# Eight layers in one program: scan products through diagonal weights, and half of four add-and-norms inside the layer in front of them

## The chip, the cores and the metric

One core of one Trainium2 chip runs the whole program in one launch. The metric is device microseconds of an execution. The kernel before has a median of 2374.55 us over 3 runs (2372.98 to 2376.62). Engines are called TensorE (PE; PEld are its weight loads), VectorE (DVE), ScalarE (ACT), GpSimd (POOL) and SP (SyncE, which here issues transfers).

## The reference

The stream x has 1024 tokens (4 sequences of 256) by 512 channels. Eight layers are applied to it, each as `x = x + layernorm(layer(layernorm(x)))`, all in float32: a grouped-query attention (32 heads of 128), an int8 feed-forward (`(x@G * x@U) @ D`), a selective scan, a linear layer whose weights come from 4-bit or 8-bit tables, a mixer that lets the 32 heads of one token attend to each other, a linear layer with routed low-rank parts (LoRA), a latent attention (32 heads) and a mixture of experts (16, top 2, and a shared one). The scan is, for each channel d and state n of 16:

```
dt = softplus(dt_in @ dt_proj + b);  dA = exp(dt * A[d,n])
h[t] = dA[t] * h[t-1] + dt[t,d] * x[t,d] * B[t,n];   y[t,d] = sum_n h[t,d,n] * C[t,n] + D[d] * x[t,d]
```

## The kernel before, in words

Every layer and every add-and-norm between two layers is a block of its own; a block ends with a barrier of all engines. Within a block each engine has its own instruction list, written out by hand, and the engines meet by semaphores. A float32 product is done as three matmuls on a high and a low part (`split_matmul`, L102), hence the many `_hi` and `_lo` names.

**`add_and_norm` (L111)**, the seam between two layers, holds 8 tiles of 128 tokens. ScalarE takes the root of the branch's variance (L226), VectorE inverts it and forms the shift (L175, L177), ScalarE applies both to the 8 branch tiles (L229), VectorE adds each to the stream (L198) and takes its sums (L185), then, for each half of 4 tiles, aggregates (L210), ScalarE takes the root (L235), VectorE inverts (L177 again), ScalarE normalises (L239), TensorE transposes (L264), ScalarE copies the high part (L245) and VectorE forms the low part (L216), from which the next layer starts. The next layer's `early` part runs in the same block on SP, GpSimd and ScalarE: its first transfers and the splitting of its weights.

**`selective_scan` (L1134)** has channels on the partitions and tokens along the row. 128 units are 4 passes (2 halves of 512 tokens by 2 pairs of channel chunks) of 32 (16 states by the 2 chunks). For a pair of units TensorE spreads one row of B and one of C over the partitions (L1219, L1226). VectorE multiplies dt*x by the B row in a PSUM bank (L1453, the drive) and scans with the decay that ScalarE made (L1461; decay L1344). ScalarE copies the C row (L1316), GpSimd multiplies the state by it (L1360), TensorE adds the 16 states up in a bank (L1262). Drives, decays and states go through rings of 2 to 4 buffers. The next pass's softplus (pieces L1285 to L1301, placed by `ACT_AT`, L1151), dt and dt*x (`DVE_AT`, L1155) and the last pass's output (L1210 to L1239, read at L1435) stand at fixed steps of the pass.

**`int8_ffn` (L828)** does 2 halves of tokens in 11 steps each on TensorE, then 4 down products per half. GpSimd casts the down weights (L879); beside it `TableBuild` (L978) makes the weights of the table layer: VectorE picks (L1079), ScalarE copies leaves (L1092), GpSimd reorders what comes back from a transfer (`in_order`, L1060), at steps 6, 9, 12 and 15.

**`head_mixer` (L1582)** works tile by tile; its result tile is copied by ScalarE at L1749. **`routed_lora` (L1884)** ends each tile on VectorE at L1999. **`latent_attention` (L2028)** runs 128 units (head by sequence) of 3.09 us, each a chain over all engines three units deep (scores L2249 and L2250, maximum L2421, exp L2324, transposes L2261, probabilities copied L2333, value and output products up to L2281); GpSimd works on queries and scores (L2367, L2373). `moe_ffn_early` (L2459) issues on SP the gate weights, 4 tiles of shared weights through 2 buffers (the third and fourth wait, L2491, for GpSimd's splitting, L2499 and L2501) and then 16 transfers of 512 KB of expert weights (L2493). The sums of a layer's branch (`branch_stats`, L92) are taken inside the layer already, tile by tile.

## Time and profile before

The profiled execution took 2376.27 us; its span, from the first to the last record, is 2374.5. Over the span PE is busy 84%, DVE 61%, ACT 48%, POOL 36%. A row of the table is a stretch of the span, with each engine's busy time in it and the TensorE clock that was granted, as a share of 2.4 GHz.

| stretch, us | what | PE | DVE | ACT | POOL | clock |
|---|---|---|---|---|---|---|
| 0-798 | attention | 723 | 353 | 454 | 281 | .98 |
| 798-960 | seam, int8 layer | 135 | 81 | 72 | 48 | .93 |
| 960-980 | seam | 7.4 | 16.6 | 16.5 | 3.3 | .50 |
| 980-1270 | scan | 209 | 264 | 167 | 187 | .90 |
| 1270-1290 | seam | 7.4 | 15.7 | 17.6 | 0 | .50 |
| 1290-1320 | table linear | 26.7 | 17.4 | 2.7 | 0 | .93 |
| 1320-1534 | head mixer | 175 | 157 | 43 | 28 | .89 |
| 1534-1559 | seam | 7.4 | 19.9 | 17.8 | 7.7 | .59 |
| 1559-1604 | LoRA | 41.7 | 13.8 | 4.2 | 0 | .92 |
| 1604-1626 | seam | 7.3 | 16.5 | 17.6 | 0 | .60 |
| 1626-2118 | latent attention | 461 | 389 | 265 | 228 | .95 |
| 2118-2146 | seam | 7.4 | 22.0 | 18.0 | 11.3 | .60 |
| 2146-2231 | router, shared expert | 77.7 | 18 | 18 | 37 | .96 |
| 2231-2363 | routed experts | 100 | 55 | 27 | 17 | .87 |

The rest, 2363 to 2374.5, is the last seam. Where one engine's busy time comes near the length of its stretch it bounds that stretch; in the seams no engine does, they wait for each other.

### The profile page before, as it was taken

What the parts mean: (1) busy time and instruction counts of PE and PEld (TensorE: products, weight loads), DVE (VectorE), ACT (ScalarE), POOL (GpSimd) and SP (SyncE); (2) the same over time, 40 slices, a digit from 0 to 9 for tenths busy, and PEclk for the clock granted to TensorE, in tenths of its full rate; (3) what the DMA queues carried; (4) which work ended last, traced back from release to release, by engine and by line L of the source; (5) the groups of instructions that cost most, each with busy time, mean ns of one, the idle gap of its engine ahead of it and who ended that gap; (6) DMA issues with size and microseconds to landing.
All of it is one profiled execution on the core that took longest, in us unless ns stands there. A gap on an engine that the chain in (4) does not pass through costs nothing. (4 is left out here: it accounts for less than half of the span.)

```text
span 2374.5 us, 33531 instructions
## 1 busy us (share of the span) xinstructions
PE 1985.9 (84%) x10955; PEld 1502.8 (63%) x10955; DVE 1445.8 (61%) x3347; ACT 1149.0 (48%) x3024; POOL 847.5 (36%) x701
## 2 busy tenths in 40 slices
PE   6899999999998589667775599786699999968992
PEld 5688878878876468423224466454478878756771
DVE  3344444444445562798996778645499898973135
ACT  3555655655656552566644401223266666652221
POOL 4533343252330042276661201101255555543202
PEclk8999999999999899698897799886799999988996
DMA  2100010010000410000000140005200000014485
GB/s 93 45 19 28 18 45 27 19 45 27 19 18 1 152 45 10 6 1 1 0 1 23 57 153 2 20 6 220 65 1 1 1 1 2 1 48 185 135 251 169
DMA packets 38687, 116.37 MB, mean 49 GB/s; under 512 B 5698, under 2 KB 6722, under 8 KB 34034
## 3 DMA queue, kind: packets, MB, share of 16 engines
q1 hardware_dynamic: 35956, 105.84, 12.9%
q0 software_dynamic: 2560, 8.39, 1.1%
q8 instruction: 90, 1.47, 0.3%
q14 instruction: 81, 0.66, 0.1%
HBM read 90.62 MB, written 23.59 MB: 48 GB/s over the span
## 5 line engine op out<-in xcount | busy, mean ns | idle before, releaser
L746 DVE TENSOR_TENSOR gqa_out_t_lo<-bank,gqa_out_t_hi 128x256 fp32r<-128x256 f32 x128 | 54.3, 424 | 306.7 <-ACT gqa_out_t_hi L648 306.7
L1262 PE MATMUL bank<-ssm_read_out,ident 128*128 128x512 f32 x256 | 154.6, 695 | 66.5 <-POOL ssm_read_out L1360 55.7
L1360 POOL TENSOR_TENSOR ssm_read_out<-ssm_state,ssm_c_row 128x512 f32<-128x512 f32 x128 | 167.5, 1309 | 95.4 <-DVE ssm_state L1461 91.9
L634 ACT ACTIVATE gqa_scores<-gqa_scores,gqa_denominators 128x128 f32<-128x128 f32 (+1 forms) x256 | 102.6, 448 | 148.8 <-DVE gqa_denominators L738 148.8
L264 PE MATMUL bank<-ident,branch 128*128 128x128 f32 x256 | 56.8, 408 | 126.6 <-ACT branch L239 126.4
L1461 DVE TENSOR_TENSOR_SCAN ssm_state<-ssm_decay,bank 128x512 f32<-128x512 f32 x128 | 155.1, 1212 | 2.3 <-ACT ssm_decay L1344 1.6
L405 POOL TENSOR_TENSOR gqa_q_sq<-gqa_q_t 128x512 f32<-128x512 f32 x64 | 66.7, 1042 | 248.1 <-ACT gqa_q_t L603 245.4
L2367 POOL TENSOR_TENSOR mla_queries_t<-mla_queries_t,mla_rotated 64x256 f32<-64x256 f32 x128 | 92.7, 725 | 165.4 <-DVE mla_rotated L2412 165.4
L264 PEld LDWEIGHTS bank<-ident,branch 128*128 128x128 f32 x256 | 49.4, 216 | 134.2 <-ACT branch L239 123.5
L1262 PEld LDWEIGHTS bank<-ssm_read_out,ident 128*128 128x128 f32 x256 | 44.4, 206 | 142.0 <-POOL ssm_read_out L1360 119.9
L2281 PE MATMUL bank<-mla_w_value_out,mla_out_t 128*128 128x512 f32 x256 | 130.7, 594 | 0.0
L409 POOL TENSOR_TENSOR gqa_q_sq_lo<-gqa_q_sq,gqa_q_sq_hi 128x512 fp32r<-128x512 f32 x64 | 83.8, 1309 | 128.3 <-DVE gqa_q_sq_hi L707 128.3
L2373 POOL TENSOR_SCALAR mla_scores<-mla_scores,mla_denominators 128x256 f32<-128x256 f32 x128 | 118.6, 927 | 24.0 <-POOL mla_queries_t L2367 22.5
L2333 ACT ACTIVATE mla_probs_t<-bank 128x384 f32<-128x384 f32 x128 | 62.8, 490 | 126.1 <-PE bank L2261 126.0
L641 ACT ACTIVATE gqa_probs_t<-bank 128x384 f32<-128x384 f32 x128 | 62.1, 485 | 123.6 <-PE bank L534 123.6
L2324 ACT ACTIVATE mla_scores<-mla_scores,mla_neg_max 128x128 f32<-128x128 f32 (+1 forms) x256 | 112.8, 444 | 11.5 <-DVE mla_neg_max L2421 11.5
L625 ACT ACTIVATE gqa_scores<-gqa_scores,gqa_neg_max 128x128 f32<-128x128 f32 (+1 forms) x256 | 113.6, 446 | 5.8 <-DVE gqa_neg_max L732 2.0
L107 PE MATMUL bank<-x_hi,gqa_w_qkv_hi 128*128 128x512 f32 x256 | 110.9, 433 | 0.5 <-ACT gqa_vals L590 0.5
L107 PE MATMUL bank<-gqa_wo_hi,gqa_out_t_hi 128*128 128x512 f32 x256 | 107.3, 419 | 1.7 <-DVE gqa_out_t_lo L746 0.9
L541 PE MATMUL bank<-gqa_probs_t,gqa_vals 128*128 128x256 f32 x256 | 78.4, 388 | 28.5 <-DVE gqa_out_t_lo L746 28.4
L107 PE MATMUL bank<-gqa_wo_hi,gqa_out_t_lo 128*128 128x512 f32 x256 | 101.7, 397 | 0.0
L107 PE MATMUL bank<-gqa_wo_lo,gqa_out_t_hi 128*128 128x512 f32 x256 | 100.9, 394 | 0.0
(430 smaller groups left out, 6430.5 us busy)
## 6 DMA issues: line engine op xcount, KB each, us to landing
gqa_weights<-in_Wqkv SPq DMA_DIRECT2D x8, 1536.0 KB, 6.5
gqa_weights<-in_Wo SPq DMA_DIRECT2D x8, 1024.0 KB, 5.0
moe_experts<-in_w SPq DMA_DIRECT2D x16, 512.0 KB, 10.9
moe_by_slot<-mix_zero SPq DMA_DIRECT2D x31, 256.0 KB, 4.6
moe_tile_rows<-moe_by_slot SPq DMA_DIRECT2D x31, 256.0 KB, 3.7
moe_tile_down<-in_down SPq DMA_DIRECT2D x31, 256.0 KB, 3.1
moe_results<-moe_tile_out SPq DMA_DIRECT2D x31, 256.0 KB, 3.4
mla_w_out<-in_w_out SPq DMA_DIRECT2D x4, 1024.0 KB, 6.4
```

The costliest lines, as they stand in the source:

```text
L107: ins = nc.tensor.matmul(out, lhs[i], rhs[j], start=start and n == 0, stop=stop and last)
L264: ins = nc.tensor.transpose(bank[t % 8][:, k * P:(k + 1) * P], tmp[:, t, k * P:(k + 1) * P], ident[:])
L409: nc.gpsimd.tensor_tensor(q_sq_lo[:, n % 2, :], q_sq[:], q_sq_hi[:, n % 2, :].bitcast(FP32), ALU.subtract).then_inc(S["q_sq"], 1)
L625: ins = nc.scalar.activation(sc[:, u % 3, lo:hi], sc[:, u % 3, lo:hi], ACT.Exp, bias=nmax[:, u % 3, i:i + 1], accum_out=den[:, u % 3, i:i ...
L634: ins = nc.scalar.activation(p, p, ACT.Copy, scale=den[:, u % 3, i:i + 1])
L1262: nc.tensor.matmul(bank[Y + i][:], ident[:], hc[:, u % READS, :], start=(n == 0), stop=(n == STATES - 1)).then_inc(S["y_mm"], 1)
L1360: nc.gpsimd.tensor_tensor(hc[:, u % READS, :], hs[:, u % SCANS, :], c_row[:, (u // 2) % CS, :], ALU.mult).then_inc(S["read"], 1)
L1461: nc.vector.tensor_tensor_scan(hs[:, v % SCANS, :], da[:, v % DECAYS, :], bank[DRIVE + v % 2][:], 0.0, ALU.mult, ALU.add).then_inc(S["scan ...
L2281: nc.tensor.matmul(bank[6 + t][:], o_t[:, j % 2, t * P:(t + 1) * P], wvo[:, pair, :], start=(pair == 0), stop=(pair == PAIRS - 1)).then_in ...
L2324: ins = nc.scalar.activation(sc[:, u % RING, lo:hi], sc[:, u % RING, lo:hi], ACT.Exp, bias=nmax[:, u % RING, i:i + 1], scale=-1.0, accum_o ...
L2367: nc.gpsimd.tensor_tensor(out, out, rot[L:P, i % 2, :], ALU.add).then_inc(S["q_add"], 1)
L2373: nc.gpsimd.tensor_scalar(p, p, den[:, u % RING, 1:2], None, ALU.mult).then_inc(S["scaled"], 1)
```

## The change

A class `FirstPart` does, inside the layer in front, for the first 4 of 8 tiles, all that `add_and_norm` did for them up to the normalising. Its steps are placed by lists: in the int8 layer beside the steps of the second half and its down products, in the mixer and the LoRA layer at the last tiles, in the latent attention in units 103 to 121. `add_and_norm` then skips these for four of the seams (`EARLY_NORMS`). In the scan the drives of the first chunk of each pair come, for the second half of the tokens, from four matmuls of dt*x, transposed, with diagonals of B, 128 tokens each; ScalarE fills the 64 diagonals in the first half, and two softplus pieces come together. In the int8 layer the reorderings stand at steps 6, 11, 14 and 17, and the table's picks and leaves are spread over 10 turns. SP's waiting transfers of shared weights and the 16 of experts are issued in the experts' own block (`load_rest`, the transfers of experts among it). A column of ones shrinks to 128 x 1, and the epsilon and the norms' small tensors are made once. A line of "..." stands for what is left out.

```diff
+EARLY_NORMS = (2, 5, 6, 7)
+PART = NT // 2
+def devs_by(n):
+    return sum(2 if m in EARLY_NORMS else 1 for m in range(1, n + 1))
+def invert_dev(chip, dve, dev, mv, shift, tiles):
+    chip.norm_ticks += 1
+    chip.nc.vector.reciprocal(dev[:, tiles], dev[:, tiles]).then_inc(chip.norm_sems["dve"], 1)
+    dve.wait_ge(chip.norm_sems["dve"], chip.norm_ticks)
+    return chip.nc.vector.scalar_tensor_tensor(out=shift[:, tiles], in0=mv[:, tiles, 0], scalar=-1.0, in1=dev[:, tiles],
+                                               op0=ALU.mult, op1=ALU.mult)
+class FirstPart:
+    def __init__(self, chip, layer):
+        self.chip, self.n = chip, layer + 1
+        self.tiles = slice(0, PART)
+    def on_vector(self, dve, step):
+        chip, nc, s, n, tiles = self.chip, self.chip.nc, self.chip.norm_sems, self.n, self.tiles
+        if step == 0:
+            dve.wait_ge(s["branch_dev"], devs_by(n) - 1)
+            invert_dev(chip, dve, chip.bdev, chip.mean_var, chip.bshift, tiles).then_inc(s["shift"], 1)
+        elif step <= PART:
+            t = step - 1
+            dve.wait_ge(s["applied"], NT * (n - 1) + t + 1)
+            chip.norm_ticks += 1
+            nc.vector.tensor_tensor(chip.stream[:, t, :], chip.stream[:, t, :], chip.branch[:, t, :],
+                                    ALU.add).then_inc(s["dve"], 1)
+            dve.wait_ge(s["dve"], chip.norm_ticks)
+            chip.norm_ticks += 1
+            nc.vector.bn_stats(chip.stream_stats[:, t, :], chip.stream[:, t, :]).then_inc(s["dve"], 1)
+        elif step == PART + 1:
+            dve.wait_ge(s["dve"], chip.norm_ticks)
+            for t in range(PART):
+                nc.vector.bn_aggr(chip.smv[:, t, :], chip.stream_stats[:, t, :]).then_inc(s["stream_stats"], 1)
+        else:
+            dve.wait_ge(s["stream_dev"], 2 * n + 1)
+            invert_dev(chip, dve, chip.sdev, chip.smv, chip.sshift, tiles).then_inc(s["inverse"], 1)
+    def on_scalar(self, act, step):
+        chip, nc, s, n, tiles = self.chip, self.chip.nc, self.chip.norm_sems, self.n, self.tiles
+        if step == 0:
+            act.wait_ge(s["branch_stats"], NT * (n - 1) + PART)
+            nc.scalar.activation(chip.bdev[:, tiles], chip.mean_var[:, tiles, 1], ACT.Sqrt, bias=chip.eps[:]).then_inc(
+                s["branch_dev"], 1)
+        elif step <= PART:
+            t = step - 1
+            if t == 0:
+                act.wait_ge(s["shift"], devs_by(n) - 1)
+            nc.scalar.activation(chip.branch[:, t, :], chip.branch[:, t, :], ACT.Identity, bias=chip.bshift[:, t:t + 1],
+                                 scale=chip.bdev[:, t:t + 1]).then_inc(s["applied"], 1)
+        elif step == PART + 1:
+            act.wait_ge(s["stream_stats"], NT * n + PART)
+            nc.scalar.activation(chip.sdev[:, tiles], chip.smv[:, tiles, 1], ACT.Sqrt, bias=chip.eps[:]).then_inc(
+                s["stream_dev"], 1)
+        else:
+            t = step - PART - 2
+            if t == 0:
+                act.wait_ge(s["inverse"], 2 * n + 1)
+            nc.scalar.activation(chip.branch[:, t, :], chip.stream[:, t, :], ACT.Identity, bias=chip.sshift[:, t:t + 1],
+                                 scale=chip.sdev[:, t:t + 1]).then_inc(s["tile_ready"], 1)
+    VECTOR_STEPS, SCALAR_STEPS = PART + 3, 2 * PART + 2
...
+        bmv, smv, stats = chip.mean_var, chip.smv, chip.stream_stats
+        bdev, bshift, sdev, sshift, eps = chip.bdev, chip.bshift, chip.sdev, chip.sshift, chip.eps
...
+        left = slice(PART if half_done else 0, NT)
...
+                dve.wait_ge(s["branch_dev"], devs_by(n))
+                invert_dev(chip, dve, bdev, bmv, bshift, left).then_inc(s["shift"], 1)
+            for part in range(half_done, 2):
...
+                for t in range(left.start, NT):
+                    nc.scalar.activation(tmp[:, t, :], branch[:, t, :], ACT.Identity, bias=bshift[:, t:t + 1],
+                                         scale=bdev[:, t:t + 1]).then_inc(s["applied"], 1)
             if not last:
                 for part in range(2):
-                    normalise(part)
+                    if part or not half_done:
+                        normalise(part)
                     if early:
...
+    norm = FirstPart(chip, 1)
+    IN_ORDER_AT = (6, IC, IC + 3, IC + 6)
+    NORM_SCALAR_AT = {0: (0,), 1: (1, 2), 2: (3, 4), 5: (5,), 6: (6, 7), 7: (8, 9)}
+    NORM_VECTOR_AT = {1: (0,), 2: (1, 2), 3: (3,), 4: (4, 5), 6: (6,)}
...
-                if n >= 6 and n - 6 < 4 * KC and (n - 6) % 3 == 0 and (n - 6) // 3 < KC:
-                    table.in_order(pool, (n - 6) // 3)
+                if n in IN_ORDER_AT:
+                    table.in_order(pool, IN_ORDER_AT.index(n))
...
+                for step in NORM_SCALAR_AT.get(n - IC, ()):
+                    norm.on_scalar(act, step)
                 if n == 0:
                     act.wait_ge(S["u_cast"], KC)
-                if n < IC:
+                if n < table.LAST - 1:
                     table.leaves(act, n + 1)
                 if n == IC - 1:
-                    for turn in range(IC + 1, TURNS + 1):
-                        table.leaves(act, turn)
+                    table.leaves(act, table.LAST)
...
+                for step in NORM_VECTOR_AT.get(n - IC, ()):
+                    norm.on_vector(dve, step)
                 if n == 0:
                     dve.wait_ge(S["g_cast"], KC)
                     table.find_bits(dve)
-                if n < IC:
+                if n < table.LAST - 1:
                     table.picks(dve, n + 1)
                 if n == IC - 1:
-                    for turn in range(IC + 1, TURNS + 1):
-                        table.picks(dve, turn)
+                    table.picks(dve, table.LAST)
...
+    LAST = 10
...
               13: ("minus", 0), 14: ("exp", 1), 15: ("out", 0), 16: ("plus", 1), 17: ("minus", 1), 18: ("out", 1),
-              19: ("ln", 0), 20: ("ln", 1)}
+              20: ("ln", 0)}
     POOL_AT = {11: ("fix", 0), 13: ("fixed", 0), 17: ("fix", 1), 19: ("fixed", 1)}
-    DVE_AT = {22: ("dt", 0), 24: ("dt", 1), 28: ("dtx", 0), 30: ("dtx", 1)}
+    DVE_AT = {22: ("dt", 0), 23: ("dtx", 0), 25: ("dt", 1), 29: ("dtx", 1)}
...
-        xp_dt = sb("xp_dt", [RANK, TOKENS])
+        xp_dt = sb("xp_dt_and_b", [RANK + STATES, TOKENS])
+        b_t = sb("b_t", [P, HALF // P, RANK + STATES])
+        diag = sb("b_diagonal", [P, STATES, HALF // P, P])
+        dtx_t = sb("dt_x_t", [P, 2, HALF // P, P])
...
+        DTX_T_AT = 28
+        FIRST_BY_PE = UNITS // 2
+        def drives(u):
+            return u + 1 if u < FIRST_BY_PE else FIRST_BY_PE + (u - FIRST_BY_PE + 1) // 2
...
+            def turn_b():
+                pe.wait_ge(S["xp_dt"], 2)
+                for b in range(HALF // P):
+                    at = HALF + b * P
+                    ins = nc.tensor.transpose(bank[DRIVE][:, b * 32:(b + 1) * 32], xp_dt[:, at:at + P],
+                                              ident[0:32, 0:32])
+                ins.then_inc(S["b_tr"], 1)
+            def turn_dtx(q):
+                pe.wait_ge(S["dtx"], 2 * q + 1)
+                pe.wait_ge(S["y_copied"], 2 * (q - 1))
+                for b in range(HALF // P):
+                    ins = nc.tensor.transpose(bank[Z][:, b * P:(b + 1) * P], dtx[:, q % 2, 0, b * P:(b + 1) * P], ident[:])
+                ins.then_inc(S["dtx_tr"], 1)
+            def drive(v):
+                q, r = divmod(v, PER_PAIR)
+                n = r // 2
+                pe.wait_ge(S["dtx_t"], q - 1)
+                pe.wait_ge(S["diag"], n + 1)
+                pe.wait_ge(S["scan"], v - 1)
+                for b in range(HALF // P):
+                    ins = nc.tensor.matmul(bank[DRIVE][:, b * P:(b + 1) * P], dtx_t[:, q % 2, b, :],
+                                           diag[:, n, b, :], start=True, stop=True)
+                ins.then_inc(S["pe_drive"], 1)
...
                 if j < 2:
                     pe.wait_ge(S["xp_lo"], j + 1)
                 else:
-                    pe.wait_ge(S["drive"], 2 * (j - 1))
+                    pe.wait_ge(S["drive"], drives(2 * j - 3))
...
+            def add_up(u):
+                q, r = divmod(u, PER_PAIR)
+                n, i = divmod(r, 2)
+                if q and n == 0:
+                    pe.wait_ge(S["y"], 2 * (q - 1) + i + 1)
+                pe.wait_ge(S["read"], u + 1)
+                nc.tensor.matmul(bank[Y + i][:], ident[:], hc[:, u % READS, :], start=(n == 0),
+                                 stop=(n == STATES - 1)).then_inc(S["y_mm"], 1)
             for u in range(UNITS):
                 q, r = divmod(u, PER_PAIR)
-                n, i = divmod(r, 2)
+                i = r % 2
+                if r == DTX_T_AT and 2 <= q + 1 < PAIRS:
+                    turn_dtx(q + 1)
+                if i == 0 and FIRST_BY_PE <= u + 2 < UNITS:
+                    drive(u + 2)
                 if i == 0 and u // 2 + 2 < UNITS // 2:
                     rows(u // 2 + 2)
                 kind, half_pair = PE_AT.get(r, (None, None))
...
                     step_in(q + 1, half_pair)
                 if kind == "out" and q:
                     out(q - 1, half_pair)
-                if q and n == 0:
-                    pe.wait_ge(S["y"], 2 * (q - 1) + i + 1)
-                pe.wait_ge(S["read"], u + 1)
-                nc.tensor.matmul(bank[Y + i][:], ident[:], hc[:, u % READS, :], start=(n == 0),
-                                 stop=(n == STATES - 1)).then_inc(S["y_mm"], 1)
+                if u:
+                    add_up(u - 1)
+            add_up(UNITS - 1)
...
+            def spread_b(n):
+                for b in range(HALF // P):
+                    ins = nc.scalar.activation(diag[:, n, b, :], ident[:], ACT.Copy,
+                                               scale=b_t[:, b, RANK + n:RANK + n + 1])
+                ins.then_inc(S["diag"], 1)
+            def copy_dtx(q):
+                act.wait_ge(S["dtx_tr"], q - 1)
+                nc.scalar.activation(dtx_t[:, q % 2], by_block(bank[Z][:]), ACT.Copy).then_inc(S["dtx_t"], 1)
...
+                if r == DTX_T_AT + 1 and 2 <= q + 1 < PAIRS:
+                    copy_dtx(q + 1)
                 kind, half_pair = ACT_AT.get(r, (None, None))
                 if kind == "out":
                     if q:
                         out(q - 1, half_pair)
                 elif kind and q + 1 < PAIRS:
                     soften(kind, q + 1, half_pair)
+                    if kind == "ln":
+                        soften("ln", q + 1, 1)
...
+                if i and q < 2 and n % 2:
+                    spread_b(STATES // 2 * q + n // 2)
...
-                if u < UNITS:
+                if u < UNITS and (r % 2 or u < FIRST_BY_PE):
                     i = r % 2
                     dve.wait_ge(S["b_mm"], u // 2 + 1)
                     if r < 2:
                         dve.wait_ge(S["dtx"], 2 * q + i + 1)
+                    if u == 0:
+                        dve.wait_ge(S["b_t"], 1)
                     if u >= 2:
                         dve.wait_ge(S["scan"], u - 1)
-                    nc.vector.tensor_tensor(bank[DRIVE + u % 2][:], dtx[:, q % 2, i, :], bank[B + (u // 2) % 2][:],
+                    nc.vector.tensor_tensor(bank[DRIVE + i][:], dtx[:, q % 2, i, :], bank[B + (u // 2) % 2][:],
...
-                    dve.wait_ge(S["drive"], v + 1)
+                    if v >= FIRST_BY_PE and v % 2 == 0:
+                        dve.wait_ge(S["pe_drive"], (v - FIRST_BY_PE) // 2 + 1)
+                    else:
+                        dve.wait_ge(S["drive"], drives(v))
...
+    norm = FirstPart(chip, 4)
+    NORM_SCALAR_AT = {8: range(PART + 1), 9: range(PART + 1, norm.SCALAR_STEPS)}
+    NORM_VECTOR_AFTER = {4: range(PART + 2), 5: (PART + 2,)}
...
+                for step in NORM_SCALAR_AT.get(t, ()):
+                    norm.on_scalar(act, step)
...
+    norm = FirstPart(chip, 5)
+    NORM_VECTOR_AFTER = {4: (0, 1), 5: (2, 3), 6: (4, 5, 6)}
...
+            for step in range(norm.SCALAR_STEPS):
+                norm.on_scalar(act, step)
...
+    norm = FirstPart(chip, 6)
+    NORM_SCALAR_AT = dict(zip((103, 105, 106, 107, 108, 116, 118, 119, 120, 121), range(norm.SCALAR_STEPS)))
+    NORM_VECTOR_AT = dict(zip((104, 106, 107, 108, 109, 111, 117), range(norm.VECTOR_STEPS)))
...
+                    if u in NORM_VECTOR_AT:
+                        norm.on_vector(dve, NORM_VECTOR_AT[u])
...
+    def load_rest(sp):
         for n in range(2, SC):
             sp.wait_ge(S["w_lo"], n - 1)
             sp.dma_start(stage[:, n % 2], d["w7"][n]).then_inc(S[f"w{n}"], 16)
         for e in range(E):
             sp.dma_start(experts[:, e], d["w7"][SC + e][:, 0:GU]).then_inc(S["experts"], 16)
...
+            @block.sync
+            def _(sp):
+                load_rest(sp)
...
-            ones = sb("ones", [P, P])
+            ones = sb("ones", [P, 1])
```

## Rows read from the trace of the kernel before

**Rows 1.** VectorE's timeline, scan, third pass (start, us, engine, line, op, out<-in)
```profile
1161.23 0.70 DVE L1453 TENSOR_TENSOR bank<-ssm_dt_x,bank 128x512 f32<-128x512 f32 x1
...
1163.15 0.70 DVE L1453 TENSOR_TENSOR bank<-ssm_dt_x,bank 128x512 f32<-128x512 f32 x1
```

**Rows 2.** part 5 of the page, the scans (busy, mean ns, idle before)
```profile
L1461 DVE TENSOR_TENSOR_SCAN ssm_state<-ssm_decay,bank 128x512 f32<-128x512 f32 x128 | 155.1, 1212 | 2.3 <-ACT ssm_decay L1344 1.6
```

**Rows 3.** TensorE's timeline, scan: adding and row matmuls
```profile
1209.38 1.88 PE L1262 MATMUL bank<-ssm_read_out,ident 128*128 128x512 f32 x4
...
1211.56 1.02 PE L1262 MATMUL bank<-ssm_read_out,ident 128*128 128x512 f32 x2
```

**Rows 4.** timelines of VectorE and TensorE, seam before the scan
```profile
962.84 0.69 DVE L185 BATCH_NORM_STATS2 norm_stats<-stream 128x6 f32<-128x512 f32 x1
...
967.71 0.16 DVE L177 SCALAR_TENSOR_TENSOR norm_stream_shift<-norm_stream_mean_var,norm_stream_dev 128x4 f32<-128x4 f32 x1
...
973.51 0.16 DVE L177 SCALAR_TENSOR_TENSOR norm_stream_shift<-norm_stream_mean_var,norm_stream_dev 128x4 f32<-128x4 f32 x1
...
979.94 0.74 PE L107 MATMUL bank<-x_hi,ssm_x_proj_hi 128*112 128x512 f32 x1 [1.69 <-PEq L121]
```

**Rows 5.** timelines of GpSimd, VectorE and SP's queue, seam before experts
```profile
2125.12 3.74 POOL L2501 TENSOR_TENSOR moe_shared_lo<-moe_shared_in,moe_shared_hi 128x1536 fp32r<-128x1536 f32 x1
...
2130.89 3.77 POOL L2501 TENSOR_TENSOR moe_shared_lo<-moe_shared_in,moe_shared_hi 128x1536 fp32r<-128x1536 f32 x1
...
2138.45 0.16 DVE L177 SCALAR_TENSOR_TENSOR norm_stream_shift<-norm_stream_mean_var,norm_stream_dev 128x4 f32<-128x4 f32 x1
...
2140.03 5.91 SPq L2493 DMA_DIRECT2D moe_experts<-in_w  x7
...
2146.69 1.40 DVE L2698 TENSOR_TENSOR moe_gate_w_lo<-moe_gate_w,moe_gate_w_hi 128x64 fp32r<-128x64 f32 x1
```

**Rows 6.** timelines of ScalarE and VectorE, latent attention
```profile
2090.70 0.49 ACT L2333 ACTIVATE mla_probs_t<-bank 128x384 f32<-128x384 f32 x1 [1.05 <-PE bank L2261]
...
2092.87 0.29 DVE L2421 CUSTOM_DVE_ANT_0 mla_scores<-bank,mla_causal 128x128 f32<-128x128 f32 x1 [0.21 <-PE bank L2250]
```

**Rows 7.** timelines of GpSimd and TensorE, end of the int8 layer
```profile
868.14 1.06 POOL L1060 COPY branch<-ffn_up_int 128x512 f32<-128x512 f32 x1 [1.30 <-DMA lut_table_weights<-branch]
...
873.30 0.80 PE L107 MATMUL bank<-ffn_down_w,ffn_hidden_hi 128*128 128x512 f32 x1 [5.07 <-POOL ffn_down_w L879]
```

**Rows 8.** TensorE's timeline, latent attention: 128 and 256 columns
```profile
1801.09 0.38 PE L2249 MATMUL bank<-mla_keys_t,mla_queries_t 128*128 128x128 f32 x2
...
1801.31 0.60 PE L2250 MATMUL bank<-mla_keys_t,mla_queries_t 128*128 128x256 f32 x2
```

**Rows 9.** L2249's weight loads (ns min/median/max, first, last start, forms)
```profile
L2249 PEld LDWEIGHTS bank<-mla_keys_t,mla_queries_t x256: 186/190/331, 1710.2 to 2103.8; 128*128 128x128 f32 x128
```

**Rows 10.** windows at two borders (length, TensorE busy, clock, DMA, GB/s)
```profile
1132.00:1145.00 13.00, 9.53 (x13) 0.61 0.00 1
1203.00:1209.00 6.00, 3.59 (x5) 0.72 0.01 3
```

**Rows 11.** ScalarE's timeline: a table load, a 128-column activation
```profile
1163.95 1.28 ACT L1301 ACT_TABLE_LOAD   x1
...
2102.84 0.39 ACT L2324 ACTIVATE mla_scores<-mla_scores,mla_neg_max 128x128 f32<-128x128 f32 x1
```

**Rows 12.** timelines of ScalarE, GpSimd and VectorE, mixer's end, its seam
```profile
1532.72 0.60 ACT L1749 ACTIVATE branch<-bank 128x512 f32<-128x512 f32 x1 [4.27 <-PE bank L1706]
...
1542.03 4.83 POOL L1879 TENSOR_TENSOR lora_w_lo<-lora_w,lora_w_hi 128x2048 fp32r<-128x2048 f32 x1
...
1544.55 2.33 DVE L177 SCALAR_TENSOR_TENSOR norm_stream_shift<-norm_stream_mean_var,norm_stream_dev 128x4 f32<-128x4 f32 x1
...
1552.52 0.16 DVE L177 SCALAR_TENSOR_TENSOR norm_stream_shift<-norm_stream_mean_var,norm_stream_dev 128x4 f32<-128x4 f32 x1
```

**Rows 13.** VectorE's timeline, last result tile of LoRA
```profile
1602.57 0.69 DVE L1999 TENSOR_TENSOR branch<-bank,lora_bias 128x512 f32<-128x512 f32 x1 [2.41 <-PE bank L1941]
```

103 lines of the change are left out of this document (54 added, 49 removed).

## The prediction

> **What bounds the kernel now.** I read the busy time of the engines stage by stage first, then the timeline of each place that the diff touches. No engine bounds the whole: the layers are separated by seams, and each has its own bound.
>
> In the scan VectorE is the bound. Its timeline shows a multiply of 0.70 us every 1163.15 - 1161.23 = 1.92 us [rows 1], and the rest of that is the scan, 1.21 us, which in 128 units waited 2.3 us altogether, 1.6 of it for ScalarE [rows 2]. TensorE has room: in the one place where its queue had filled up, two adding matmuls and two row matmuls, a whole pair of units, went through in 1211.56 - 1209.38 = 2.18 us, against 3.84 us that VectorE needs for the pair [rows 3].
>
> At a seam (add, normalise, transpose) the bound is the chain between VectorE and ScalarE: per tile an add and its sums, 0.69 each, then for each half the shift that releases the normalising. The first half of the tiles has its shift at 967.71, the second at 973.51, 5.80 later, and 6.3 behind that one's end TensorE starts the next layer [rows 4].
>
> At the seam in front of the experts GpSimd splits weights from 2125.12 to 2128.86 and from 2130.89 to 2134.66; operations of VectorE on two SBUF operands stand still meanwhile, and the second shift comes at 2138.45. And the seam then doesn't end with VectorE but with SP: its last expert transfers are issued from 2140.03 to 2145.94 [rows 5].
>
> In the latent attention TensorE is the bound and the others have little room: ScalarE waits 1.05 us in a unit of 3.09, VectorE 0.21 [rows 6]. In the int8 layer TensorE waits once for 5.07 us, for GpSimd's last cast of the down weights; GpSimd had spent 1.30 us waiting and 1.06 us copying on a table reordering that stands ahead of the last two casts [rows 7].
>
> **The change, part by part.**
>
> *Scan, second half.* 32 of the 64 multiplies there leave VectorE: 32 x 0.70 = **-22.4**, if TensorE can deliver. It gets four matmuls of 128 columns instead. A full-precision matmul of 128 columns was followed by the next 0.22 us later, its two weight loads hidden [rows 8], so a block is 0.88, and a pair on TensorE 2.18 + 0.88 = 3.06 against VectorE's new 3.84 - 0.70 = 3.14. The block is released by the end of scan 2k and needed one scan and one multiply later, 1.92; from 0.1 (wait) + 0.88 + 0.2 (drain) it has 0.7 to spare. TensorE's two extra projections in the third of the four passes are covered by what VectorE does there beside the scan. The bound from above: loads of 0.19 [rows 9] all exposed, 0.88 + 8 x 0.19 = 2.40, a pair of 4.58. I take 0.88, the nearest row.
>
> At half clock the pair is 6.12. Around the two borders in the second half the clock was 0.61 over 13 us and 0.72 over 6, that is 10.1 + 3.4 = 13.5 us at the 1.2 GHz level [rows 10]; the drop came both times after TensorE had waited for the pair's results to be read. If those stayed as long, 2.2 pairs would pass in them and each lose 2.98: 6.6. VectorE has its own work at the borders, so not every lost pair lengthens the pass. I take **+3.6** (0 to 8).
>
> *Scan, ScalarE.* In the first half it builds the diagonals: 64 small activations. A 128-column one lasted 0.39 [rows 11], of which neighbours overlap some 0.1, so 4 x 0.29 = 1.2 a state. The Trainium skill (ScalarE: Activation LUTs, "What ACT_TABLE_LOAD costs") gives 280 ns + 0.833 ns a column with a pointer operand and 93 ns of overlap, which would be the same 0.29. ScalarE is short of time only between steps 7 and 20 of a pass, where the softplus pieces stand; there VectorE's waits for it, 1.6 in all, lie [rows 2]. Four of the diagonals fall into it (+4.7), and two table loads of 1.28 go (-2.6) [rows 11]: +2.1 in each of the first two passes, **+4.2** (0 to 9). The same section puts a switch at about 2.66 us with its drain; then the two that go would outweigh the diagonals and this term would be near zero. The trace shows the function 0.01 us behind the load, so I keep 1.28. Transposing B and the two transposes of dt*x lie in front of other waits: 0.
>
> Scan together: -22.4 + 3.6 + 4.2 = -14.6.
>
> *Int8 layer.* The reordering goes from ahead of the last two casts to behind them. At most 1.30 + 1.06 come back; GpSimd would then wait for the hidden tile, so I take **-1.8** (-2.4 to 0). Table picks bunched at the end of the first half are late by a microsecond or two, which nobody but VectorE sees. *Seam behind it:* the add, sums and normalising of four tiles run beside matmuls of 3.7 us a step, and in the seam the second half takes the first's place: **-5.8** [rows 4].
>
> *Head mixer and its seam.* VectorE's four add-and-sums take 4 x 1.45 from about 1526.6, aggregates to 1532.8, shift 1534.2; ScalarE then normalises four tiles (0.73 each, as ScalarE's other wide ones) until 1537.1, and only then copies the last result tile, which it did at 1532.72 [rows 12]. The seam starts 4.5 later. It saves a table load, 1.28. Then VectorE's shift meets GpSimd's splitting of the next weights, which runs 4.83 and already held a shift for 2.33 [rows 12]: it starts 4.5 later too and ends at 1551.4, so the shift is there, against 1552.7 before: **-1.1**. If the shift slips in ahead of GpSimd (they are some 0.3 apart) it is -5.7.
>
> *LoRA and its seam.* VectorE had 2.41 free per tile [rows 13]; the steps overflow this, the first half's shift comes at 1603.8, and ScalarE's four normalisings end at 1606.8, 2.6 behind the old end. A table load less, 1.28, and 5.8 in the seam (the pattern of rows 4 repeats here and behind the scan): **-4.4**.
>
> *Latent attention.* Four units in a row get an add and sums of 1.45 on VectorE, which has 0.21 free: it falls back by 1.25 a unit, 5.0. Behind it stand the maximum, then ScalarE's exp, and behind that the copy of the output for which TensorE waits; about 1.5 of lateness is covered there. So 3.5, and two switches to the square root and back (2 x 2.9 of ScalarE against 1.05 free) cost some 0.75 each: **+5.0** (1 to 12; the upper end if each add also waits for GpSimd's operations).
>
> *Seam in front of the experts.* No table load is saved (exp runs to the end). The second half's adds take the first's place; the shift is held up by GpSimd until the first split's end, 2128.9, against 2138.6. The rest of the seam, 6.1 to VectorE's last low half, ends at 2135.0; the splits end at 2134.7. SP's 16 + 2 transfers now come after the seam, so VectorE ends it and not SP. The layer starts at 2135.4 instead of 2146.35: **-10.9**. The moved transfers are issued from there, which is about when they were issued before; the routed experts' stage begins 85 us later. Two shared tiles come with them and are split some 4 us later, still ahead of their matmul. In return GpSimd is idle when the router's weights are split, an operation of 1.40 that used to wait [rows 5]: **-1.2**. The ones column and the single epsilon: 0.
>
> Sum: -14.6 - 1.8 - 5.8 - 1.1 - 4.4 + 5.0 - 10.9 - 1.2 = **-34.8**. From the profiled execution, 2376.27, that is 2341.5; it lies 1.7 above the median of the runs, 2374.55, from which it is **2340**.
>
> **Rivals.**
>
> *TensorE becomes the bound of the second half.* For it: every block has four new weights for only 128 columns each. Against it: the 0.22 of rows 8. If a load as long as a pass (0.11) is exposed each time, the block is 1.76, the pair 3.94, 0.10 above the old one: 32 x 0.10 + 4.2 - 20.2 (all other terms) = -12.8, **2362**. With the whole 0.19 exposed the pair is 4.58: 32 x 0.74 + 4.2 - 20.2 = +7.7, **2382, slower**. It turns slower from a pair of 3.84 + 16/32 = 4.34, a block of 2.16. The Trainium skill (TensorE: Matmul & The Clock Gate, "Part 3: Packing small matmuls") says that a weight load overlaps a running matmul only in another row group; all of these use all rows. By its P/1.2 the block would be 0.88 + 8 x 0.107 = 1.73. Rows 8 speak against it.
>
> *Norm work inside layers costs more than it moves.* Attention at 12 instead of 5, lora late by 4 more: -24, **2351**.
>
> *Less in the way.* The diagonals and the clock cost nothing, the mixer's shift goes ahead of GpSimd: -34.8 - 4.2 - 3.6 - 4.6 = -47, **2327**.
>
> **Chances.** Forecast (2332 to 2350) 0.67; TensorE bound at 2362 0.08, and slower 0.04; norm work 0.10; less in the way 0.11. Range 2326 to 2358. About 0.2% (5 us) is what a measurement here can tell from nothing: faster 0.93, within it 0.02, slower 0.05.
>
> **What would show it.** Pairs of scans 3.14 apart in the second half (3.9 or more: first rival); VectorE waits for ScalarE near steps 20 and 52 of 2 to 3 us; seams 5.8 shorter, except behind the mixer; the last result copy of the mixer behind four normalisings; TensorE gaps in the attention in four or five units near its 105th; the experts' layer starting 17 us behind the attention's end instead of 28. A scan stage not at least 8 us shorter, or an attention over 10 us longer, makes the forecast wrong.

## The result, and the profile after

The changed kernel takes 2330.82 us (median of 5 runs, 2330.04 to 2337.91) against 2376.62 of the kernel before; the ratio is 0.9819, with a 95% interval of 0.9808 to 0.9831, that is 43 us less (40 to 46), where 34.8 were forecast. The forecast time was 2340, within 2326 to 2358; it started from a median before of 2374.55 over 3 runs, which is 2376.62 over the 5 runs of this comparison. The profiled execution took 2332.80 us, 43.5 less than that of before. Its page, head and part 1:

```profile
span 2330.8 us, 34114 instructions
PE 1990.3 (85%) x11223; PEld 1525.9 (65%) x11223; DVE 1423.8 (61%) x3315; ACT 1166.1 (50%) x3093; POOL 845.8 (36%) x701
```

The shares hardly move, as nothing here is bound by one engine throughout. What moved is seen stage by stage. In this table a layer is the time from TensorE's first matmul of it to the end of its last, a seam what lies between two layers; all from the two traces. The sum ends with the last transfer issued; both spans are 2.1 longer.

| stretch | before | after | change | forecast |
|---|---|---|---|---|
| int8 layer | 137.51 | 134.80 | -2.7 | -1.8 |
| seam before the scan | 22.15 | 15.88 | -6.3 | -5.8 |
| scan | 285.62 | 262.37 | -23.3 | -14.6 |
| mixer and its seam | 213.74 | 213.20 | -0.5 | -1.1 |
| LoRA and its seam | 66.59 | 62.71 | -3.9 | -4.4 |
| latent attention | 490.00 | 495.40 | +5.4 | +5.0 |
| seam before the experts, and the experts' layer | 216.35 | 203.00 | -13.4 | -12.1 |
| all the rest | 940.43 | 941.33 | +0.9 | 0 |
| sum | 2372.39 | 2328.69 | -43.7 | -34.8 |

Seven rows of eight are within 1.3 us of the forecast; of the difference of 8.9 us, 8.7 stand in the scan. The stretches also scatter by themselves: the first layer, which none of the kernels below touches, took 764.4 to 767.2 us in them, and the LoRA layer near 43.6 or near 45.1, with a half norm in it (43.7 in all_three, 45.1 in the changed kernel) as without one (43.6 before, 45.1 in add_up_alone). In the kernels below that leave the changed int8 layer as it is, this took 133.3 to 136.0; so with the mixer, 190.0 to 193.1, and the latent attention, 494.0 to 496.8. The close agreement in the rows of the int8 layer, the mixer and LoRA is therefore in part luck; the seams repeat to a few tenths, except where a chance is named below.

Where the forecast held, after shows it in the same kind of rows. TensorE's wait for the last cast of the down weights, 5.07 in [rows 7], is 1.8 shorter:

```profile
874.42 0.50 PE L113 MATMUL bank<-ffn_down_w,ffn_hidden_hi 128*128 128x512 f32 x1 [3.29 <-POOL ffn_down_w L952]
```

The attention's waits that before did not have, from TensorE's timeline (in brackets the wait and for whom): behind the first root 1.57, in three of the four units with an add and sums 0.77, 1.05 and 0.77, near the second root 0.85, always for ScalarE's copy of the output; 5.0 us together:

```profile
2002.76 0.67 PE L2446 MATMUL bank<-mla_probs_t,mla_latent_twice 128*128 128x256 f32 x2 [1.57 <-ACT mla_out_t L2517]
...
2016.49 0.67 PE L2446 MATMUL bank<-mla_probs_t,mla_latent_twice 128*128 128x256 f32 x2 [0.77 <-ACT mla_out_t L2517]
...
2020.86 0.67 PE L2446 MATMUL bank<-mla_probs_t,mla_latent_twice 128*128 128x256 f32 x2 [1.05 <-ACT mla_out_t L2517]
...
2024.95 0.67 PE L2446 MATMUL bank<-mla_probs_t,mla_latent_twice 128*128 128x256 f32 x2 [0.77 <-ACT mla_out_t L2517]
...
2047.68 0.67 PE L2446 MATMUL bank<-mla_probs_t,mla_latent_twice 128*128 128x256 f32 x2 [0.85 <-ACT mla_out_t L2517]
```

The seam in front of the experts, timelines of VectorE, GpSimd and SP's queue; they answer to [rows 5]. The only shift stands still from 2097.23 to 2098.48, the end of GpSimd's subtraction; the last low half of x ends at 2104.4 and the block with it; SP issues its 2 + 16 transfers behind that (from 2104.69), and the low part of the router's weights takes 0.23 instead of 1.40:

```profile
2094.72 3.74 POOL L2684 TENSOR_TENSOR moe_shared_lo<-moe_shared_in,moe_shared_hi 128x1536 fp32r<-128x1536 f32 x1
...
2097.23 1.25 DVE L131 SCALAR_TENSOR_TENSOR stream_shift<-stream_mean_var,stream_dev 128x4 f32<-128x4 f32 x1
...
2101.96 2.48 DVE L255 TENSOR_TENSOR x_lo<-bank,x_hi 128x512 fp32r<-128x512 f32 x4 [1.09 <-ACT x_hi L307]
...
2104.69 0.80 SPq L2674 DMA_DIRECT2D moe_shared_in<-in_w  x2
...
2104.97 0.23 DVE L2885 TENSOR_TENSOR moe_gate_w_lo<-moe_gate_w,moe_gate_w_hi 128x64 fp32r<-128x64 f32 x1
...
2105.55 12.97 SPq L2676 DMA_DIRECT2D moe_experts<-in_w  x16
```

And the mixer's last tile: the copy of the result stands behind ScalarE's four normalisings, as forecast:

```profile
1504.35 2.93 ACT L186 ACTIVATE branch<-stream,stream_shift,stream_dev 128x512 f32<-128x512 f32 x4 [0.76 <-DVE stream_shift L131]
...
1507.19 0.57 ACT L1912 ACTIVATE branch<-bank 128x512 f32<-128x512 f32 x1
```

In the scan, the second half's pairs, where nothing holds them up, start 3.03 to 3.08 apart (forecast 3.14), 3.84 before, as here in VectorE's timeline; two scans without a multiply between them take 2.32:

```profile
1127.47 0.69 DVE L1610 TENSOR_TENSOR bank<-ssm_dt_x,bank 128x512 f32<-128x512 f32 x1
...
1128.08 2.32 DVE L1621 TENSOR_TENSOR_SCAN ssm_state<-ssm_decay,bank 128x512 f32<-128x512 f32 x2
...
1130.51 0.70 DVE L1610 TENSOR_TENSOR bank<-ssm_dt_x,bank 128x512 f32<-128x512 f32 x1
```

### The profile page after: what moved, and what is told of

Read it like the earlier page. It is cut to its first block and busy times, and to the rows that moved or that the text cites. A ratio compares the mean times of both kernels' runs of the same rounds, so it can differ in the third digit from the quotient of the medians.

```text
span 2330.8 us, 34114 instructions
## 1 busy us (share of the span) xinstructions
PE 1990.3 (85%) x11223; PEld 1525.9 (65%) x11223; DVE 1423.8 (61%) x3315; ACT 1166.1 (50%) x3093; POOL 845.8 (36%) x701
## 5 line engine op out<-in xcount | busy, mean ns | idle before, releaser
L1378 PE MATMUL bank<-ssm_read_out,ident 128*128 128x512 f32 x256 | 133.2, 624 | 25.9 <-POOL ssm_read_out L1515 21.6
L113 PE MATMUL bank<-x_lo,gqa_w_qkv_hi 128*128 128x512 f32 x256 | 101.2, 395 | 0.0
```

What stands on the lines that cost most here:

```text
L113: ins = nc.tensor.matmul(out, lhs[i], rhs[j], start=start and n == 0, stop=stop and last)
L1378: nc.tensor.matmul(bank[Y + i][:], ident[:], hc[:, u % READS, :], start=(n == 0), stop=(n == STATES - 1)).then_inc(S["y_mm"], 1)
```

## The experiments

**What the scan gained, and from which edit.** In the trace of before there was a wait that the prediction had not read. At the border into the second pass the adding matmul of the first state waits 3.49 us for VectorE to read y (the matmul starts the bank anew), and in TensorE's queue the next B row stands behind it, for which VectorE then waits 2.29. The third pass has the same wait. Timelines of TensorE and VectorE, before:

```profile
1067.49 2.08 PE L1262 MATMUL bank<-ssm_read_out,ident 128*128 128x512 f32 x2 [3.49 <-DVE ssm_y_t L1435]
...
1074.04 0.69 DVE L1453 TENSOR_TENSOR bank<-ssm_dt_x,bank 128x512 f32<-128x512 f32 x1 [2.29 <-PE bank L1219]
...
1142.02 0.70 DVE L1453 TENSOR_TENSOR bank<-ssm_dt_x,bank 128x512 f32<-128x512 f32 x1 [2.29 <-PE bank L1219]
```

The change moves the adding matmul behind the next rows, drive and projection (`add_up(u - 1)`). The diff shows these lines, and the prediction gives them no term. To price the edit alone, it was made in the kernel before (`add_up` is the function of the change, "..." its body):

```diff
+            def add_up(u):
...
-                if q and n == 0:
-                    pe.wait_ge(S["y"], 2 * (q - 1) + i + 1)
-                pe.wait_ge(S["read"], u + 1)
-                nc.tensor.matmul(bank[Y + i][:], ident[:], hc[:, u % READS, :], start=(n == 0),
-                                 stop=(n == STATES - 1)).then_inc(S["y_mm"], 1)
+                if u:
+                    add_up(u - 1)
+            add_up(UNITS - 1)
```

> The kernel before with one edit: TensorE's adding matmul of a unit is issued one unit later, behind the rows and the projection that stand in front of the next. Theory A (rows queued behind the adding matmul that waits for VectorE's reading of y): VectorE's two waits of 2.29 us for a B row, near steps 4 of the second and third pass, go; the scan layer is 4.0 to 5.0 us shorter, the granted clock still falls at the borders. Theory B (the reordering is only there for the drives): the two waits stay, the layer is within 0.5 us of before.

Measured: ratio to before 0.9971 (0.9961 to 0.9980), 6.9 us faster; the scan 279.84, 5.8 shorter than before. Both 2.29 waits are gone. Theory A's mechanism stands, its size was a little low. TensorE's granted clock still falls at the borders, but for other times: 0.87 over 13 us at the one into the third pass, that is 3.4 us at the 1.2 GHz level where [rows 10] give 10.1, and 0.57 over 8 us at the next, 6.9 where they give 3.4. The opposite, in the changed kernel:

```diff
-                if u:
-                    add_up(u - 1)
-            add_up(UNITS - 1)
+                add_up(u)
```

> The changed kernel with the adding matmul back at its own unit. Theory A: the border into the second pass costs 2.2 us again (3rd pair 6.4 instead of 4.2); in the second half TensorE's queue stands still for each read-out while drives wait behind it, so pairs grow from 3.05 to 3.3 or more and the scan is 6 to 14 us longer. Theory B: GpSimd is never late for TensorE, the scan is under 1 us longer.

Measured: scan 274.10, 11.7 longer than in the changed kernel (one execution, 2341.58 us), inside the range of theory A. The 2.29 is back, and VectorE waits for TensorE's drives, once for 3.72. The four matmuls that it waits for there take 1.92 us, and 1.05 away from the border. Timelines of VectorE and TensorE, and the window of TensorE over the border into the third pass (length, busy time, granted clock, DMA, GB/s):

```profile
1063.04 0.70 DVE L1608 TENSOR_TENSOR bank<-ssm_dt_x,bank 128x512 f32<-128x512 f32 x1 [2.29 <-PE bank L1338]
...
1129.50 1.92 PE L1328 MATMUL bank<-ssm_b_diagonal,ssm_dt_x_t 128*128 128x128 f32 x8
...
1131.45 2.33 DVE L1619 TENSOR_TENSOR_SCAN ssm_state<-ssm_decay,bank 128x512 f32<-128x512 f32 x2 [3.72 <-PE bank L1328]
```

```profile
1122.00:1135.00 13.00, 11.52 (x35) 0.74 0.00 1
```

The same stretch of the changed kernel:

```profile
1120.00:1133.00 13.00, 12.45 (x51) 1.00 0.00 1
```

So holding the addition back is worth 5.8 us without the drives and 11.7 with them (the second by one execution). The clock has a part in the second figure: where the adding matmul waits in front of the drives, TensorE is granted 0.74 of 2.4 GHz over the border, and where the drives and rows stand in front of it, 2.4 GHz throughout. How large this part is, no run separates.

**The price of a drive, and of the diagonals.** Times of the passes tell them apart. A pass is taken from VectorE's reading of y to the next (the first from the first scan), as in these rows of the changed kernel, 1184.16 - 1121.83 = 62.33:

```profile
1121.83 1.38 DVE L1590 SCALAR_TENSOR_TENSOR ssm_y_t<-ssm_x_t,ssm_d,bank 128x512 f32<-128x512 f32 x2
...
1184.16 1.38 DVE L1590 SCALAR_TENSOR_TENSOR ssm_y_t<-ssm_x_t,ssm_d,bank 128x512 f32<-128x512 f32 x2
```

Each row is one profiled execution; add_up_undone, no_diagonals and ln_apart were executed only once:

| kernel | pass 1 | pass 2 | pass 3 | pass 4 | scan |
|---|---|---|---|---|---|
| before | 68.97 | 67.98 | 69.94 | 57.89 | 285.62 |
| add_up_alone | 68.12 | 64.62 | 67.18 | 58.88 | 279.84 |
| vector_drives | 68.12 | 64.62 | 67.40 | 57.93 | 278.78 |
| no_diagonals | 68.13 | 64.61 | 67.41 | 58.65 | 280.91 |
| add_up_undone | 68.33 | 68.70 | 68.00 | 48.37 | 274.10 |
| ln_apart | 68.58 | 66.54 | 64.28 | 47.51 | 267.78 |
| after | 68.09 | 62.95 | 62.33 | 47.51 | 262.37 |
| retimed | 68.13 | 63.01 | 61.10 | 47.51 | 260.45 |
| copy_later | 68.09 | 62.93 | 58.06 | 47.50 | 258.08 |

All drives by VectorE again, the diagonals still filled:

```diff
-        FIRST_BY_PE = UNITS // 2
+        FIRST_BY_PE = UNITS
```

> The changed kernel with all drives by VectorE; ScalarE still fills the 64 diagonals, TensorE and ScalarE still turn and copy dt*x, and none of it is used. Theory C (a multiply costs VectorE the distance of two scans, 1.92 less 1.11, 0.81 us, and the second half then loses 6 to 7 us to new waits of its third pass): the scan is 32 x 0.81 - 6.6 = 19.3 us longer, 17 to 21. The prediction's terms (0.70 each, clock 3.6): 18.8 longer with pairs of 3.84; if only 0.70 and no loss: 22.4.

Measured: ratio to before 0.9874 (0.9855 to 0.9893), the scan 278.78, 16.4 longer than in the changed kernel. That is just below theory C's range: its 0.81 a multiply is right (the fourth pass: 57.93 - 47.51 = 10.4, of 14 multiplies at 0.81 = 11.3; the first two of the second half come before the reading of y and so fall into pass 2, 64.62 - 62.95 = 1.67), but the third pass gives only 67.40 - 62.33 = 5.1 of 16 x 0.81 = 13.0. There 7.9 are lost.

On top of this, no diagonals and no turned dt*x:

```diff
-                if r == DTX_T_AT and 2 <= q + 1 < PAIRS:
-                    turn_dtx(q + 1)
...
-                if r == DTX_T_AT + 1 and 2 <= q + 1 < PAIRS:
-                    copy_dtx(q + 1)
...
-                if i and q < 2 and n % 2:
-                    spread_b(STATES // 2 * q + n // 2)
```

> As the run with all drives by VectorE, and ScalarE fills no diagonal, nor are dt*x turned and copied. Prediction: the first two passes are 9.4 us shorter than with the diagonals (4.7 each; its +4.2 is net of the table loads). Theory D (ScalarE is ahead of VectorE by up to four decays, and this lead plus the table loads that went covers the diagonals): the first two passes are within 0.5 us of those with diagonals.

Measured: the first two passes are the same to 0.01 us. The 64 activations of 0.39 cost nothing as long as the logarithms come together. Then the logarithms, whose table loads the prediction had set against the diagonals, in the changed kernel:

```diff
-              20: ("ln", 0)}
+              19: ("ln", 0), 20: ("ln", 1)}
...
-                    if kind == "ln":
-                        soften("ln", q + 1, 1)
```

> The changed kernel with the two softplus logarithms in two steps as before, so four table loads a pass instead of two. Theory D (ScalarE's lead hides them while VectorE does all multiplies): the first two passes are within 0.7 us; in the third, where a pair is 3.05, 2 loads more (2.56) come against one break less long: between -1 and +2.6. Prediction: each pass 2.6 longer, 7.7 in all.

Measured: 0.5, 3.6 and 2.0 us more in the first three passes, the scan 5.4 longer. Theory D (within 0.7 in the first two) fell in the second pass: with two table loads more the lead of ScalarE does not do there. Read with add_up_alone (logarithms apart, no diagonals: 68.12 and 64.62) the four cases are complete: ScalarE hides the diagonals, or the two loads, but not both.

**The third pass.** VectorE's new waits in it, from its timeline of the changed kernel (1.40 and 1.08 for TensorE's drives, 0.39 and 2.11 for the decay of ScalarE, and 1.61 at 1175.01, for which the trace names nobody), sum 6.6:

```profile
1132.60 2.33 DVE L1621 TENSOR_TENSOR_SCAN ssm_state<-ssm_decay,bank 128x512 f32<-128x512 f32 x2 [1.40 <-PE bank L1328]
...
1139.89 2.33 DVE L1621 TENSOR_TENSOR_SCAN ssm_state<-ssm_decay,bank 128x512 f32<-128x512 f32 x2 [1.08 <-PE bank L1328]
...
1146.48 2.33 DVE L1621 TENSOR_TENSOR_SCAN ssm_state<-ssm_decay,bank 128x512 f32<-128x512 f32 x2 [0.39 <-ACT ssm_decay L1497]
...
1155.39 1.22 DVE L1621 TENSOR_TENSOR_SCAN ssm_state<-ssm_decay,bank 128x512 f32<-128x512 f32 x1 [2.11 <-ACT ssm_decay L1497]
...
1175.01 1.22 DVE L1621 TENSOR_TENSOR_SCAN ssm_state<-ssm_decay,bank 128x512 f32<-128x512 f32 x1 [1.61 <-issue]
```

Only places in the queues were changed:

```diff
-    PE_AT = {1: ("z", 0), 5: ("z", 1), 9: ("out", 0), 12: ("out", 1)}
+    PE_AT = {1: ("z", 0), 7: ("z", 1), 11: ("out", 0), 14: ("out", 1)}
...
-        DTX_T_AT = 28
+        DTX_T_AT = 26
```

> The changed kernel's scan with TensorE's steps of a pass placed otherwise: the second projection at 7 instead of 5, the transposes of the output at 11 and 14 instead of 9 and 12, those of dt*x at 26 instead of 28. Theory G (in the third pass drives are late because they stand in TensorE's queue behind steps that wait for ScalarE, 1.40 and 1.08 us of VectorE's idle time, and because the turned dt*x comes late, 1.61): the third pass, 62.3 from reading y to reading y, is 3 to 4 us shorter, the scan 262.4 becomes 258 to 259.5. Rival (TensorE simply has too much work in that pass, busy 96% of 1120 to 1145): under 1 us shorter.

Measured: third pass 61.10, 1.2 shorter, between the two theories and nearer to the rival; ratio to before 0.9805 (0.9790 to 0.9820), an interval that overlaps the changed kernel's, and this run also has by chance a LoRA seam 2.4 shorter (below). The waits for drives are 0.90, 0.39 and 0.39 instead of 1.40 and 1.08. The wait of 1.6 has only moved, and the rows around it show whose it is. Timelines of TensorE, ScalarE and VectorE in retimed:

```profile
1168.28 0.60 PE L1317 MATMUL bank<-ident,ssm_dt_x 128*128 128x128 f32 x4
...
1168.92 0.60 ACT L1461 ACTIVATE ssm_dt_x_t<-bank 128x512 f32<-128x512 f32 x1 [5.43 <-PE bank L1317]
1169.41 0.71 ACT L1497 ACTIVATE ssm_decay<-ssm_dt,ssm_a 128x510 f32<-128x510 f32 x1
...
1170.21 1.22 DVE L1621 TENSOR_TENSOR_SCAN ssm_state<-ssm_decay,bank 128x512 f32<-128x512 f32 x1 [1.59 <-issue]
```

ScalarE, which works up to four decays ahead, stood 5.43 us at the copy of the turned dt*x, because TensorE, which is not ahead, reached the transposes only then; the decay queued behind the copy came at 1169.41, and VectorE, waiting for it, went on at 1170.21. So, with TensorE's steps as in retimed, copy and logarithms were moved in ScalarE's list (with the LoRA subtraction in four, below):

```diff
-              20: ("ln", 0)}
+              21: ("ln", 0)}
...
-                if r == DTX_T_AT + 1 and 2 <= q + 1 < PAIRS:
+                if r == DTX_T_AT + 5 and 2 <= q + 1 < PAIRS:
```

> The changed kernel with TensorE's steps placed as in the run retimed, the LoRA subtraction in four, and two steps of ScalarE moved: the copy of the turned dt*x from one unit behind the transposes to five, the two logarithms from step 20 to 21. Theory H (in retimed the copy still stood 5.4 us in ScalarE's queue for transposes that TensorE, which is not ahead, reaches late, with decays behind it, so VectorE's 1.59 us wait only moved): with the copy later that wait goes, and the one behind the logarithms falls from 2.11 to near 1.5. The third pass is 59 to 60 instead of 61.1 in retimed, the scan 258.2 to 259 instead of 260.5, the whole 2320 to 2323. Rival (the copy then comes too late for the first drive of the next pass): the wait turns up at TensorE at the border and the scan is as in retimed or longer.

Measured: third pass 58.06, scan 258.08, a little better than expected. The 1.59 is gone, and the wait behind the logarithms, 2.11 in retimed, is 0.80:

```profile
1151.61 1.22 DVE L1621 TENSOR_TENSOR_SCAN ssm_state<-ssm_decay,bank 128x512 f32<-128x512 f32 x1 [0.80 <-ACT ssm_decay L1497]
```

The whole took 2324.02 (2322.42 to 2329.76), where 2320 to 2323 were expected; ratio to before 0.9797 (0.9782 to 0.9812).

**The seam in front of the experts.** The half norm inside the attention and the moved transfers act on one seam, so each was undone by itself. Transfers back into the seam, by the lines of `load_rest` in `sync` again:

```diff
         sp.dma_start(steps[:], d["steps7"]).then_inc(S["consts"], 16)
-
-    def load_rest(sp):
-
         for n in range(2, SC):
...
-            @block.sync
-            def _(sp):
-                load_rest(sp)
```

> The changed kernel with SP's two waiting transfers of shared weights and the 16 of experts back in the seam. Theory E (the two parts of this seam pay only together: the third and fourth shared tile wait for GpSimd's splits, which end where they ended before, and 16 transfers of 0.81 us stand behind them): SP ends the seam some 13 us behind the last split, the seam is 11 to 13 us longer than the changed kernel's 20.1, and the whole 11 to 13 slower. Prediction's step read alone (VectorE's chain is 10.9 shorter, SP only 1.4 behind it): 2 us longer.

Measured: seam 31.72 instead of 20.12, 11.6 longer; the whole 2342.10, ratio to before 0.9869 (0.9853 to 0.9885). SP's queue, its last rows in the seam: the second waiting transfer goes when GpSimd's second split is done, the 16 behind it until 2111.52, and only then does the experts' block begin.

```profile
2096.70 3.46 POOL L2685 TENSOR_TENSOR moe_shared_lo<-moe_shared_in,moe_shared_hi 128x1536 fp32r<-128x1536 f32 x1
...
2100.19 0.33 SPq L2672 DMA_DIRECT2D moe_shared_in<-in_w  x1
2100.56 10.96 SPq L2674 DMA_DIRECT2D moe_experts<-in_w  x16
2111.92 0.10 POOL L2739 MEMSET moe_ones<- 128x1 f32 x1 [11.76 <-POOLq L203]
```

No half norm in the attention:

```diff
-EARLY_NORMS = (2, 5, 6, 7)
+EARLY_NORMS = (2, 5, 6)
...
-    NORM_SCALAR_AT = dict(zip((103, 105, 106, 107, 108, 116, 118, 119, 120, 121), range(norm.SCALAR_STEPS)))
+    NORM_SCALAR_AT = {}
-    NORM_VECTOR_AT = dict(zip((104, 106, 107, 108, 109, 111, 117), range(norm.VECTOR_STEPS)))
+    NORM_VECTOR_AT = {}
```

> The changed kernel without the half norm inside the latent attention (all 8 tiles in the seam again), transfers still in the experts' block. Prediction: attention 5.0 shorter, seam longer by what VectorE's second shift loses (2098.5 against about 2108.5, near 9.5 to 10): 4 to 5 slower in all. Rival (the half norm costs as much as it moves): within 1 us.

Measured: attention 489.80, 5.6 shorter, seam 29.89, 9.8 longer: 4.2 by the stages; ratio to before 0.9836 (0.9819 to 0.9852) against 0.9819, intervals that overlap. With the transfers in the seam it is 31.72 long, against 32.63 before: the half norm then buys 0.9 of seam for 5.6 of attention, a loss. The moved transfers without the half norm shorten the seam by 2.7 (29.89 against 32.63). Both together shorten it by 12.5, for 5.4 of attention.

**The mixer's seam.** The prediction had the shift held by GpSimd's subtraction until its end, with 0.3 us between this and slipping in ahead. The changed kernel was held (timelines of GpSimd and VectorE):

```profile
1516.26 4.49 POOL L2046 TENSOR_TENSOR lora_w_lo<-lora_w,lora_w_hi 128x2048 fp32r<-128x2048 f32 x1
...
1516.48 4.29 DVE L131 SCALAR_TENSOR_TENSOR stream_shift<-stream_mean_var,stream_dev 128x4 f32<-128x4 f32 x1
```

In the run vector_drives the shift started 0.27 ahead of the subtraction and took 0.20, and that seam is 18.22 long instead of 20.60:

```profile
1530.52 0.20 DVE L131 SCALAR_TENSOR_TENSOR stream_shift<-stream_mean_var,stream_dev 128x4 f32<-128x4 f32 x1
...
1530.79 4.57 POOL L2046 TENSOR_TENSOR lora_w_lo<-lora_w,lora_w_hi 128x2048 fp32r<-128x2048 f32 x1
```

No edit of that kernel touches this seam. Counted from the shift, the LoRA weights landed 0.5 us later there (1.8 us ahead of it, 2.3 in the changed kernel), and the subtraction started that much later. The same happened in retimed, where the shift was 0.23 ahead and the seam is 18.16. To take the chance out:

```diff
-        nc.gpsimd.tensor_tensor(w_lo[:], w[:], w_hi[:].bitcast(FP32), ALU.subtract).then_inc(S["w_lo"], 1)
+        for k in range(KC):
+            ins = nc.gpsimd.tensor_tensor(w_lo[:, k], w[:, k], w_hi[:, k].bitcast(FP32), ALU.subtract)
+        ins.then_inc(S["w_lo"], 1)
```

> The changed kernel with GpSimd's subtraction for the LoRA weights (4.5 us in one instruction) in four instructions of a quarter. Theory F (a VectorE operation on two SBUF operands stands still only until GpSimd's running instruction ends): the shift behind the mixer takes at most 1.4 instead of 4.3 and the seam is 3 to 3.5 us shorter than 20.6. Rival (VectorE stands still as long as GpSimd has such work queued): no change.

Measured: seam 17.35, 3.2 shorter; 2325.66 us, ratio to before 0.9795 (0.9779 to 0.9812). The interval overlaps the changed kernel's, so the gain is shown by the seam and not by the total. The shift waits for one instruction of the four (4.96 us together) and passes before the next:

```profile
1512.62 4.96 POOL L2047 TENSOR_TENSOR lora_w_lo<-lora_w,lora_w_hi 128x512 fp32r<-128x512 f32 x4
1512.84 1.06 DVE L131 SCALAR_TENSOR_TENSOR stream_shift<-stream_mean_var,stream_dev 128x4 f32<-128x4 f32 x1
```

The Trainium skill (SBUF — State Buffer, "Who interferes with whom") describes the port pair that the two engines share as a lock held for the whole instruction, needed by VectorE for two SBUF inputs. Both rows agree: 4.29 against one instruction of 4.49, 1.06 against one of 1.27, and a free shift takes 0.16 to 0.20.

Without the half norm in the mixer:

```diff
-EARLY_NORMS = (2, 5, 6, 7)
+EARLY_NORMS = (2, 6, 7)
...
-    NORM_SCALAR_AT = {8: range(PART + 1), 9: range(PART + 1, norm.SCALAR_STEPS)}
-    NORM_VECTOR_AFTER = {4: range(PART + 2), 5: (PART + 2,)}
+    NORM_SCALAR_AT = {}
+    NORM_VECTOR_AFTER = {}
```

> The changed kernel without the half norm inside the head mixer. Prediction (mixer 3.3 to 4.5 longer, its seam 5.8 shorter at best and held by GpSimd's subtraction): 1.1 slower in all, between 0 and 2. Stages: mixer 187.5 to 189 instead of 192.6, seam 25 to 26.3 instead of 20.6. Rival (the half norm there is a loss, TensorE's clock falls while it waits for ScalarE's copies): 1 to 3 faster.

Measured: mixer 189.83 and seam 26.38, together 216.21 against 213.20, 3.0 longer; 2335.16 us, ratio to before 0.9837 (0.9821 to 0.9852). The half norm seems to be a gain there, but its size is open: without it mixer and seam took 213.74 us in the trace of before, 215.35 in add_up_alone and 216.21 here, and with it 212.2 to 213.7 in the six kernels in which the shift was held, the changed one among them. The ratio to before overlaps that of the changed kernel.

**Together.** The places of TensorE's steps as in retimed, the LoRA subtraction in four, and the shared experts' subtractions in four each; the edit for these:

```diff
-        nc.gpsimd.tensor_tensor(w_lo[:, n], w, w_hi[:, n].bitcast(FP32), ALU.subtract).then_inc(S["w_lo"], 1)
+        for k in range(4):
+            c = slice(k * WN // 4, (k + 1) * WN // 4)
+            ins = nc.gpsimd.tensor_tensor(w_lo[:, n, c], w[:, c], w_hi[:, n, c].bitcast(FP32), ALU.subtract)
+        ins.then_inc(S["w_lo"], 1)
```

> The changed kernel with TensorE's steps placed as in the run before, the subtraction for the LoRA weights in four and those for the shared experts' in four each. The parts stand in different layers, so they should add: 3.3 for the LoRA weights, 0 to 1 for the shared experts', 3 to 4 in the scan by theory G: 6.5 to 8 faster than the changed kernel, 2323 by the profiled executions; without theory G 3.5 to 4.5.

Measured: 2322.26 us (2318.97 to 2329.97), ratio to before 0.9782 (0.9764 to 0.9800), 10.5 less in the profiled executions than the changed kernel. The parts: scan 1.9 (3 to 4 expected), LoRA seam 3.2; the experts' seam, at 20.29, gained nothing. The rest lies in stretches that were not touched (the first layer 0.9, the LoRA layer 1.4, the attention 1.2, the experts 1.8) which scatter as much without an edit. So 5.1 us of it come from the edits, where 6.5 to 8 were expected. The interval of all_three lies below the changed kernel's (0.9808 to 0.9831); that of copy_later touches it, and the two are not told apart from each other, though the scan of copy_later is 2.4 shorter.

## Why the prediction was right or wrong

*Scan, second half: the mechanism right, the term mis-sized.* Forecast -22.4 and +3.6, measured -16.4 (after against vector_drives). Three things make this up. A multiply costs VectorE not its 0.70 of [rows 1] but the distance that it puts between two scans: 1.92 with it and, by the pairs of 3.04, 1.11 or 1.12 without, so 0.81, and 32 of them 25.9. The clock term was 0: the windows over both borders of the second half show 1.00, where [rows 10] had 0.61 and 0.72; the forecast carried the old clock over to queues that had changed. And some 9.5 are lost again, 7.9 of them in the third pass, 0.9 in the fourth: TensorE reaches drives late behind steps that wait for ScalarE, and ScalarE stands at a copy for TensorE with decays behind it. (Nearly all the rest lies ahead of the first scan, which came 18.46 us into the layer against 17.68; with the same code there it was 17.67 in all_three and 18.47 in copy_later.) Retimed and copy_later won 4.3 of the 7.9 back (62.33 to 58.06). The prediction said of this pass that TensorE's extra work was covered and that the transposes lie in front of other waits, 0: this was its wrong sentence. It counted what work lies where, not what stands behind a waiting instruction in each queue.

*The block of four matmuls.* Forecast 0.88, and the pair on TensorE 3.06. In a row of eight records (two passes a matmul) of 1.05 the next matmul starts 0.81 behind the first, so 0.81; in the fourth pass most pairs come 3.08 apart (3.52 once, where VectorE waits 0.39 for a drive) with TensorE busy 13.00 of 13.00 us. VectorE needs 3.03 and TensorE 3.08: both are at their limit there. The first rival, exposed weight loads with blocks of 1.73 or more, did not come: the line of the drives has 256 records of 275 ns, as many weight loads with a median of 192 ns run beside them, and the whole block fits in 0.81.

The line of the drives in the changed kernel (duration in ns, minimum, median, maximum), and TensorE's windows over the border into the fourth pass and inside it:

```profile
L1328 PE MATMUL bank<-ssm_b_diagonal,ssm_dt_x_t x256: 272/275/348, 1116.0 to 1227.6; 128*128 128x128 f32 x128
```

```profile
1182.00:1190.00 8.00, 6.89 (x34) 1.00 0.00 0
1197.00:1210.00 13.00, 13.00 (x65) 1.00 0.01 1
```

*ScalarE: wrong.* Forecast +4.2, measured 0 in the kernel as it is. The sum assumed that ScalarE is short between steps 7 and 20 because VectorE's waits for it lay there. They were 1.6 us altogether, and in add_up_alone, with ScalarE's list unchanged, the first two passes are as long as with all the diagonals. The end of the term's range, 0 to 9, held it. The zero does not come from a longer table switch, as the prediction considered: in ln_apart each load is 1.28 long, starts 0.02 behind the activation in front of it, and the next function 0.01 behind its end. The four cases fit ScalarE's lead over VectorE, up to four decays, as what hides the one or the other.

*The adding matmul held back: left out.* It is the largest miss: 5.8 of the 8.7. The changed order stands in the diff, and the 2.29 us wait for a B row stands in the trace of before; the prediction looked at VectorE's waits for ScalarE (1.6 of 2.3 in [rows 2]), and that group is the scans alone. The multiplies are another line, L1453, and the idle time in front of them, 4.8 us for TensorE's rows, it did not read.

By these, the scan is: drives -16.4, adding matmul -5.8, and 1.1 between add_up_alone and vector_drives, most of it in the fourth pass, which comes from neither the diagonals nor a part that was tried alone: -23.3. The split depends on the order in which the edits are taken: with the addition undone last it is worth 11.7, and everything else in the scan 11.5. The drives and the held-back addition need each other for 5.9 us.

*The seams and half norms: the mechanisms as said where they were tried, the sizes with small misses.* Seams 6.3, 5.4 (LoRA) and 12.5 shorter against 5.8, 5.8 and 10.9; the order in which engines end the experts' seam came as said, GpSimd at 2103.40, VectorE at 2104.4, SP later, with no wait for its transfers. The attention's +5.0 was +5.4 (5.6 against its own undoing); TensorE's waits are 2.6 in three units with an add, where 3.5 were forecast, and 2.4 at the two roots, where 1.5 were. In the mixer's term the two shift times given, 1551.4 and 1552.7, differ by 1.3, not 1.1. What the prediction did not say is that the experts' seam's two edits need each other. The half norms of the int8 and the LoRA layer were not undone by themselves; for them only the seams and the rows above speak.

*Chances.* The 2330.82 us lie within the whole range (2326 to 2358) but just below the forecast's own (2332 to 2350), towards the case of less in the way (2327). Of that case two parts came: the diagonals and the clock cost nothing. The third, the shift ahead of GpSimd, did not come in the profiled run and came by chance in two others. That the total stays inside the range is partly luck: the lost drives made the scan 2.4 longer than forecast, and that set off a part of the adding matmul's 5.8, which was in no term or rival.

## What to carry to other kernels

Read, for the engine that bounds a stage, the idle time in front of every line that it executes, not of its costliest alone, and for each wait what stands behind it in the other engine's queue: an instruction moved by one place was worth 5.8 us here, and 11.7 once the drives stood behind it too. Price an instruction that is taken out by the distance between its neighbours with and without it. When a step of an engine that runs ahead waits for one that does not, put it late in the first one's list (the copy four units later and the logarithms one step: 3.0 us together, of which the waits put 1.6 to the copy). Cut a long GpSimd instruction on SBUF into pieces where VectorE, on the path, needs a short operation on two SBUF tensors beside it: 3.2 us in the LoRA seam, nothing in the experts'. And try two edits of one seam together as well as apart.

## What the runs showed of the hardware

- Two scans in a row on VectorE start 1.11 apart though each is recorded with 1.21; a multiply between them adds 0.81, more than its own record of 0.70.
- A shift of 0.16 us on VectorE with two SBUF operands took 4.29 us beside a GpSimd subtraction that had started 0.22 us before, 0.20 when it came 0.27 ahead of one, and 1.06 with the subtraction in four.
- TensorE ran eight full-array passes of 128 columns, each pair with new weights, in 0.81 us, with the next matmul right behind. Its granted clock was 1.00 of 2.4 GHz over the border into the third pass in the changed kernel, 0.61 on average in the kernel before, and 0.74 with the drives but the waiting matmul in front of them.
